# A gated cross-attention layer on one core: fewer waits in TensorE's queue, and another order of the stages within a row

**Trace summary.** The page is one execution under the profiler, slowest core; times in us unless marked ns, Lnnn a source line. Parts: engine busy times, 40 slices in busy tenths (PEclk is TensorE's granted clock), DMA queues, the critical chain, the costliest instruction groups (busy, mean ns, idle before and its releaser), DMA issues.

```text
span 827.3 us, 15268 instructions
## 1 busy us (share of the span) xinstructions
PE 749.3 (91%) x5378; PEld 684.8 (83%) x5378; DVE 612.0 (74%) x1693; ACT 568.8 (69%) x1441; POOL 258.4 (31%) x415
## 2 busy tenths in 40 slices
PE   4599899999999999999999999998999999999786
PEld 3478788888888888888889888988888898889676
DVE  5789778695978869596886959688686868869540
ACT  4487786767767676876768686775868677686631
POOL 1260333325032332413233341313333141332323
PEclk9889999999999999999999999999999999999887
DMA  7535143341523343152334326133432514333000
GB/s 231 142 79 133 28 115 91 95 117 40 139 56 99 91 117 96 50 142 58 85 91 121 91 60 146 48 93 85 114 91 71 139 43 104 74 98 91 21 13 13
DMA packets 76259, 74.67 MB, mean 90 GB/s; under 512 B 10917, under 2 KB 75142, under 8 KB 76182
## 3 DMA queue, kind: packets, MB, share of 16 engines
q1 hardware_dynamic: 75606, 73.16, 35.3%
q10 hardware_dynamic: 576, 0.52, 0.3%
HBM read 14.02 MB, written 4.19 MB: 22 GB/s over the span
## 4 chain that ended last, share of the span: by engine, by line
DVE 44%; PE 24%; ACT 17%; issue 5%; SPq 2%; DMA 1%; POOL 1%; POOLq 0%; ACTq 0%; DVEq 0%
DVE neg_max L658 9%; DVE probs L670 8%; ACT probs L763 7%; PE g_ps L833 6%; DVE pt_lo L606 6%; PE g_ps L835 6%; PE g_ps L834 5%; DVE ot_lo L606 4%; DVE inv_sums L668 3%; DVE v L582 3%; ACT xt L749 3%; ACT L763 2%; PE g_ps L880 2%; DVE q_stage L582 2%; ACT h L770 2%
## 5 line engine op out<-in xcount | busy, mean ns | idle before, releaser
L763 ACT ACTIVATE probs<-sp_ps,neg_max 128x333 f32<-128x333 f32 x256 | 138.2, 540 | 162.7 <-DVE neg_max L658 160.1
L658 DVE TENSOR_REDUCE neg_max<-sp_ps 128x1 f32<-128x333 f32 x256 | 126.0, 492 | 74.2 <-PE sp_ps L860 72.9
L867 PE MATMUL sp_ps<-ident,probs 128*128 128x128 f32 (+1 forms) x768 | 133.0, 282 | 17.8 <-DVE probs L670 16.2
L797 ACT ACTIVATE pt_hi<-sp_ps 128x384 fp32r<-128x384 f32 x256 | 124.6, 487 | 27.6 <-PE sp_ps L867 27.5
L606 DVE TENSOR_TENSOR pt_lo<-sp_ps,pt_hi 128x384 fp32r<-128x384 f32 x256 | 140.0, 547 | 1.2 <-ACT pt_hi L797 1.1
L860 PE MATMUL sp_ps<-k_full,q_full 128*128 128x334 f32 x512 | 133.4, 342 | 6.4 <-DMA q_full<-q_stage 6.4
L867 PEld LDWEIGHTS sp_ps<-ident,probs 128*128 128x128 f32 (+1 forms) x768 | 90.2, 144 | 49.5 <-DVE probs L670 41.2
L670 DVE TENSOR_SCALAR probs<-probs,inv_sums 128x333 f32<-128x333 f32 x256 | 109.3, 427 | 9.0
L880 PE MATMUL g_ps<-pt_hi,v 128*128 128x256 f32 (+1 forms) x384 | 108.7, 312 | 0.0
L880 PE MATMUL g_ps<-pt_lo,v 128*128 128x256 f32 (+1 forms) x384 | 97.9, 283 | 0.0
L503 POOL TENSOR_SCALAR neg_mean<-moments 128x3 f32<-128x3 f32 x16 | 3.1, 193 | 281.6 <-DVE moments L626 281.6
(11 more groups left out here) (124 smaller groups left out, 1986.8 us busy)
## 6 DMA issues: line engine op xcount, KB each, us to landing
q_full<-q_stage SPq DMA_DIRECT2D x252, 128.0 KB, 2.6
k_full<-k_stage SPq DMA_DIRECT2D x128, 167.0 KB, 3.0
x_in<-in_x SPq DMA_DIRECT2D x16, 256.0 KB
rows<-in_x SPq DMA_DIRECT2D x16, 256.0 KB, 3.3
out<-rows SPq DMA_DIRECT2D x32, 128.0 KB, 1.9
c_in<-in_ctx SPq DMA_DIRECT2D x16, 77.0 KB
rows<-in_L_xattn_Wkv SPq DMA_DIRECT2D x2, 512.0 KB, 5.1
wfc_in<-in_L_ffn_W_fc SPq DMA_DIRECT2D x1, 1024.0 KB, 8.6
```

Of the source, the lines that this page charges most:

```text
L658: nc.vector.tensor_reduce(neg_max[:, s % 4:s % 4 + 1], sp_ps[n % SHARED][:, 0:KEYS], AX.X, ALU.max, negate=True).then_inc(max_ready, 1)
L763: nc.scalar.activation(probs[s % 2][:, :], sp_ps[n % SHARED][:, 0:KEYS], ACT.Exp, bias=neg_max[:, s % 4:s % 4 + 1], accum_out=sums[:, s:s ...
L797: nc.scalar.activation(hi, source, ACT.Copy).then_inc(pt_hi_ready, 1)
L867: last = nc.tensor.transpose(sp_ps[n % SHARED][0:KROWS[c], c * P:(c + 1) * P], probs[n % 2][:, c * P:c * P + KROWS[c]], ident[:, :])
```

**Timings so far.**

| what | value |
|---|---|
| median of 3 runs | 828.68 us (826.01 to 832.02) |
| the profiled execution: its time, its span | 829.06 us, 827.3 us |
| TensorE (PE) busy | 749.3 us, 91% |
| VectorE (DVE) busy | 612.0 us, 74% |
| ScalarE (ACT) busy | 568.8 us, 69% |
| GpSimd (POOL) busy | 258.4 us, 31% |
| granted TensorE clock, mean | 0.979 |
| chain that ended last, by engine | DVE 44%, PE 24%, ACT 17%, issue 5% |

**Computes.**

```python
def attention(latents, ctx):                  # 16 x 256 x 256 and 16 x 77 x 256
    lat, med = _layernorm(latents, ...), _layernorm(ctx, ...)
    q = lat @ Wq                              # 8 heads of 64
    k, v = concat(lat @ Wkv, med @ Wkv)       # 333 keys
    attn = softmax((q @ k.T) * 8)             # per head, 256 x 333
    return (attn @ v) @ Wo
...
x = x + tanh(g_xattn) * attention(_layernorm(x), ctx)
x = x + tanh(g_ffn) * ffn(_layernorm(x))      # h = gelu(lin_fc(.)), 1024 wide; lin_proj(h)
# lin_*: the weight is fake-quantised to 8 bits, a LoRA term and a bias are added
```

**Modification.** In TensorE's queue each wait for a unit's probabilities (p_ready) is noted (`seen`). VectorE gives p_ready of unit n after the low parts that come before it in its order. So the two waits for pt_split of each head's step are dropped (one stays for the last units), and a wait for a bank (g_free) is left out where the bank was filled at least one step before the step of the unit last seen; its count is taken all the same. The wait for the second half of the keys moves from step 8's scores to the item K0, except in the last row. FILL has another order: LN comes a step earlier, XT moves from step 6 to 3, XS from 6 to 5, YT comes after K0, and FC stands one step later with Q0 ahead of its last part, in an odd step instead of an even one. The items of the first two rows (FIRST_ROW, SECOND_ROW) stay.

```diff
 FILL = [
-    [("PJ", -2, 0, 0), ("PJ", -2, 0, 1)],
-    [("PJ", -2, 0, 2), ("LN", 1)],
-    [("PJ", -2, 0, 3)],
-    [("PJ", -2, 1, 0), ("PJ", -2, 1, 1)],
+    [("PJ", -2, 0, 0), ("LN", 1), ("PJ", -2, 0, 1)],
+    [("PJ", -2, 0, 2)],
+    [("PJ", -2, 0, 3), ("PJ", -2, 1, 0), ("PJ", -2, 1, 1)],
+    [("PJ", -2, 1, 2), ("XT", 1)],
     [("WO", -1, 0)],
-    [("WO", -1, 1)],
-    [("XT", 1), ("XS", 1), ("PJ", -2, 1, 2)],
-    [("YT", -1), ("PJ", -2, 1, 3)],
-    [("K", 1, 0), ("K", 1, 1), ("FC", -1, 0), ("FC", -1, 1), ("FC", -1, 2), ("FC", -1, 3)],
-    [("Q", 1, 0)],
+    [("WO", -1, 1), ("PJ", -2, 1, 3), ("XS", 1)],
+    [],
+    [("K", 1, 0), ("YT", -1)],
+    [("K", 1, 1)],
+    [("FC", -1, 0), ("FC", -1, 1), ("FC", -1, 2), ("Q", 1, 0), ("FC", -1, 3)],
     [("V", 1, 0)],
+    [("K", 1, 2)],
     [("V", 1, 1)],
-    [("K", 1, 2)],
     [("K", 1, 3)],
+    [("V", 1, 2)],
     [("Q", 1, 1)],
-    [("V", 1, 2)],
 ]
 PJ_PARTS = 4
...
-            busy = {}
+            busy, seen = {}, [-B * STEPS]
 
             def settle(*ks):
+
+
 
                 for k in ks:
                     if k in busy:
-                        busy.pop(k)
-                        pe.wait_ge(g_free[k], tok.due(g_free[k]))
+                        count = tok.due(g_free[k])
+                        if busy.pop(k)[1] + 1 > seen[0]:
+                            pe.wait_ge(g_free[k], count)
 
             def settle_stages(*names):
 
                 for k in range(BANKS):
-                    if k in busy and busy[k] in names:
+                    if k in busy and busy[k][0] in names:
                         settle(k)
 
-            def take(k, name):
+            def take(k, name, step):
                 settle(k)
-                busy[k] = name
+                busy[k] = name, step
                 return k
...
                 if n % STEPS == STEPS // 2:
-                    wait_for_k(1)
+                    if n // STEPS == B - 1:
+                        wait_for_k(1)
                     wait_for_q(1)
...
             def transposes(n):
+
+
+
                 pe.wait_ge(p_ready, tok.due(p_ready))
+                seen[0] = n
...
-            def values(v_parity, head, k):
+            def values(n, v_parity, head, k):
 
                 if head == 0:
                     settle_stages("V")
-                take(k, "O")
+                take(k, "O", n)
...
                     if name == "K" and args[0] == 0:
                         pe.wait_ge(xt_split, tok.due(xt_split))
+                        if row >= 0:
+                            wait_for_k(1)
...
                     if part == PJ_PARTS - 1:
+                        busy[k] = name, n
                         last.then_inc(g_to_vector, 1)
...
                     run_scores, run_transposes, head = units(n)
-                    if head is not None:
-                        pe.wait_ge(pt_split, tok.due(pt_split))
                     if run_scores:
                         scores(n)
                     for item in fill:
                         if b == -1 and item[0] in SPLIT_ORDER:
                             pe.wait_ge(proj_w_lo, SPLIT_ORDER.index(item[0]) + 1)
-                        fill_item(item, b)
+                        fill_item(item, b, n)
                     if run_transposes:
                         transposes(n - 1)
                     if head is not None:
-                        pe.wait_ge(pt_split, tok.due(pt_split))
-                        values(parity if s >= 4 else 1 - parity, head, OUTPUT_BANK[n])
+                        if not live(n - 1):
+                            pe.wait_ge(pt_split, B * STEPS)
+                        values(n, parity if s >= 4 else 1 - parity, head, OUTPUT_BANK[n])
```

More of the change, by code:

```diff
@@ L882, in values, with fill_item @@
                 last.then_inc(o_full, 1)
-            def fill_item(item, row):
+            def fill_item(item, row, n):
                 name, rel, args, k = item
@@ L905, in fill_item @@
                         wait_for_q(0)
-                    take(k, name)
+                    take(k, name, n)
                     tiles, width, w = (2, N, wq_hl) if name == "Q" else (1, KP, wkv_hl)
@@ L975, in fill_item @@
                 elif name == "FW":
-                    n = args[0]
-                    if n == 0:
+                    w = args[0]
+                    if w == 0:
                         pe.wait_ge(ld_lora_a, 32)
-                    pe.wait_ge(quant_ready, ffn_banks[n][2])
-                    take(k, name)
+                    pe.wait_ge(quant_ready, ffn_banks[w][2])
+                    take(k, name, n)
                     for j in range(4):
-                        if n < 4:
-                            f, t = divmod(n, DT)
+                        if w < 4:
+                            f, t = divmod(w, DT)
                             raw = wfc_in[:, 4 * f + j, t * P:(t + 1) * P]
                         else:
-                            m, t = 2 * (n - 4) + j // DT, j % DT
+                            m, t = 2 * (w - 4) + j // DT, j % DT
                             raw = wpj_in[:, t, m * P:(m + 1) * P]
@@ L995, in fill_item @@
                         for i in range(2):
-                            m = 2 * (n - 4) + i
+                            m = 2 * (w - 4) + i
                             last = nc.tensor.matmul(g_ps[k][:, i * D:(i + 1) * D], lora_a[:, D + m * P:D + (m + 1) * P],
```

**Effect.** Run time went down by 2.7%.

| | before | after |
|---|---|---|
| median | 828.72 us (826.01 to 832.02, 4 runs) | 806.34 us (804.21 to 807.81, 4 runs) |
| span of the profiled execution | 827.3 us | 805.4 us |
| first WO of all starts at | 85.69 us | 92.08 us |
| 15 rows from there to the first WO of the last row | 708.17 us | 680.38 us |
| from there to the end | 33.4 us | 32.9 us |

The ratio is 0.9726 (95% interval 0.9683 to 0.9769), so the kernel became faster. The spans divide it up: 27.8 us less in the rows, 6.4 us more at the start, 0.5 us less at the end.

What follows compares the result with a forecast made beforehand. The prediction took TensorE to bound the kernel, with only 2.64 us a row to be won. Net 1.3 us a row, times 15, is 20 us: 828.7 - 20 gives 809 us, range 796 to 823.

Steps and rivals of the forecast that it cites:

- The waits: The waits dropped from TensorE's queue: nearly free, as TensorE's list has none for pt_lo; worth 0 to 3 us.
- The stretch from FC to the output projection WO: From the end of FC to the first WO, VectorE is the chain; 1.2 of 1.62 us a row come back.
- LN's move and the three PJ parts ahead of WO: Before the first WO: LN one step up and three PJ parts there help win the 1.2 us; no separate size.
- one unit and one Q part less for VectorE behind FC: Between FC and WO, VectorE does one unit (1.5 us) and one Q part (0.6 us) less, hence 1.2 us.
- The stretch from WO to FC's end: From the first WO to the next FC's end: about 0.6 us a row won at YT, about 0.5 lost to probs.
- the wait of YT for ScalarE's xt: Between WO and FC's end, YT no longer waits for xt's banks; about 0.6 us a row won.
- late probabilities: Between WO and FC's end, XS, two residuals and a PJ finish make probs late by about 0.5 us.
- The way to slower that was feared: Units 6 and 7 wait for VectorE, YT for the second residual's normalisation: 2 us a row, 839 us; slower 0.07.
- The sum: Whole kernel: net 1.3 us a row, times 15 is 20 us, from 828.7 to 809 us.
- The rows: The 15 rows: 1.3 us won in each, 20 us in all.
- The table load: ScalarE loads a table for 1.28 us after GELU, before the next exponential, which makes VectorE late before WO.

**Why the prediction was right in its time, and where it was wrong.**

**The main cause.** The gain comes from the order of the stages and not from the dropped waits. With the waits dropped and the order left, the kernel took 828.63 us against 828.47 us; with the order changed and the waits left, 807.53 us. In a steady row the order takes TensorE's time without work from 1.62 + 1.02 = 2.64 us to 0.38 + 0.57 = 0.95 us, and with 0.23 us less busy time a row takes 45.8 instead of 47.7 us. The two largest waits of a row of before are gone: the 0.91 us of the output projection WO for ot_lo (the low part of a head's output) and the 0.73 us of YT for ScalarE's xt.

**The waits were forecast as free, 0 to 3 us: right.** The trace of before had no entry for TensorE waiting for pt_lo (the low part of the transposed probabilities), and the run with the waits alone dropped has the ratio 1.0002 (0.9986 to 1.0019). A wait whose semaphore has long been reached left no trace in this kernel.

**The stretch from FC to the output projection WO was forecast to win 1.2 us a row: right in size, wrong in the reason that gave the size.** It won 1.62 - 0.38 = 1.24 us of time without work. The prediction named LN's move and the three PJ parts ahead of WO too, but took the size from one unit and one Q part less for VectorE behind FC. With just that done (the new order only from step 7 on, the late half) WO still waited 0.83 us a row for ot_lo. With the new order only in steps 0 to 6, the early half (LN a step up, three PJ parts together, XT ahead of WO), that wait was gone, though VectorE had the unit and the Q part to do as before. So what lies in the few steps right ahead of WO decides, not the load of VectorE over the whole stretch; that the size came out is luck. Which of the three early moves does it was not separated: with LN alone put back the wait stayed away, but TensorE then stood 1.41 us at XT, which also gives VectorE time.

**The stretch from WO to FC's end was forecast to win 0.1 us a row; it won 0.45.** As forecast, the wait of YT for ScalarE's xt went (0.73 us in a row of before), and late probabilities came in its place. The trace of after has 0.15 us of idle time at YT and two waits for probabilities:

```profile
421.56 0.66 PE L952 MATMUL g_ps<-ident,rows 128*128 128x128 f32 x4 [0.15 <-POOL rows L524]
422.45 0.55 PE L875 MATMUL sp_ps<-ident,probs 128*128 128x128 f32 x3 [0.23 <-DVE probs L670]
424.41 0.55 PE L875 MATMUL sp_ps<-ident,probs 128*128 128x128 f32 x3 [0.19 <-DVE probs L670]
```

So the wait for xt was worth 0.73 us and not 0.6, and the late probabilities cost 0.42 us and not 0.5. The prediction left out the wait for yt_lo at FC (0.16 us in the row of before, gone after) and gave YT no new wait. The remaining 0.13 us belong to no wait that the trace names. The way to slower that was feared, late units 6 and 7 and YT waiting for the second layer norm at 2 us a row, is there at 0.42 + 0.15 us.

**The sum missed two terms that went against each other.** The rows were to give 20 us (15 times 1.3) and gave 708.17 - 680.38 = 27.8 us: a steady row won 1.92 us, 0.35 more than forecast between WO and FC's end and 0.23 in busy time, which was not forecast to change. The start was to cost nothing and cost 6.4 us: the first output projection starts at 92.08 instead of 85.69 us. The windows from 40 to 60 us show where, before and then after (columns: window, us, busy us of PE, PEld, DVE, ACT, POOL, PEclk, DMA share, GB/s):

```profile
40.00:60.00 20.00, 19.20 (x103) 14.57 (x100) 16.67 (x41) 17.11 (x40) 14.83 (x4) 0.83 0.33 73
```

```profile
40.00:60.00 20.00, 14.10 (x63) 10.15 (x64) 13.72 (x28) 13.62 (x31) 13.43 (x4) 0.83 0.26 61
```

At the same mean clock (0.83) TensorE is busy 5.1 us less in that window. 3.69 us of it is one wait for VectorE's scaled LoRA rows (line 698), which in VectorE's queue come behind the split xt_lo, moved up by a step; another 1.41 us is a wait for probabilities. The wait of 3.69 us is seen with all orders that have XT and XS early, and is 1.0 us with the waits alone dropped or with the late half alone. The rest of the 6.4 us stands right ahead of the first WO: in the new order the transposes XT of the next row lie there (1.0 us, which the kernel before has behind that WO, so this part only changes sides), and from 80 to 90 us the granted clock was 0.83 where it was 1.00 before. What came out is 27.8 - 6.4 + 0.5 = 21.9 us in the spans, near the forecast 20 because the two misses offset each other, which is luck.

**What the prediction did not see: neither half of the new order makes the kernel faster without the other.** The kernel took 829.99 us with the early half alone, 850.93 us with the late half alone and 806.34 us with both. The early half does gain 9.2 us over 15 rows, which its start loses again; the late half loses 21.4 us there. Each half removes a wait and makes another, which the other half covers:

- WO with the early half no longer waits for ot_lo, but YT then waits 1.27 us for the second layer norm's rows. K0 ahead of YT (a late move) fills that time.
- K0 in step 7 needs the split of XT, which takes 1.6 us of ScalarE for xt, 0.8 for the high part and 0.9 of VectorE for the low part. With XT and XS in step 6 K0 waits 2.43 us a row; XT in step 3 and XS in step 5 (early moves) cover it.
- With K0 ahead of YT and FC left in its even step, FC waits 1.32 us for yt_lo, and the probabilities behind FC are waited for 0.90 us, as VectorE's normalisation takes 1.43 us beside GpSimd's subtraction for the low part of h (0.74 us before, 0.51 us with the whole change); that kernel took 843.67 us. FC one step later, with K1 and a head's values between YT and FC, covers it, and the exponential behind FC starts 2.74 instead of 3.53 us after FC's end, as no head output stands between GELU and the table load.
- XT in step 3 needs LN in step 0: with LN alone in step 1 XT waits 1.41 us a row for the normalised input and the kernel took 823.29 us.

**The table load** of 1.28 us behind GELU was read rightly as a part of the chain; it stays. The Trainium skill, page "ScalarE: Activation LUTs", section "What ACT_TABLE_LOAD costs", states about 1283 ns for the load, and a drain of about 1380 ns with it. The trace agrees on the first. It shows no time for a drain: in the kernel with K0 ahead of YT and FC in its even step, ScalarE ends a head's high part at 452.18 us, loads from 452.19, and starts the exponential at 453.49 us. So the switch cost 1.3 us here.

**What to carry to other kernels.**

In a row of stages shared by several engines, take each item that TensorE waits for, write down what must run between its maker and its use, with durations from the trace (here xt, high and low part, 3.3 us in all; the second layer norm and its residual before YT; the load behind GELU), and see that TensorE has that much other work in between; moving one item moves the wait to the next, so an order is to be judged whole and not by halves. Taking out waits that the trace never shows as a releaser gained nothing here (828.63 against 828.47 us). The first rows, whose steps hold extra work, have to be counted apart: here they took back 6.4 of 27.8 us. And an instruction moved beside one of another engine may not keep its duration: VectorE's normalisation of a unit takes 0.40 us alone and took up to 1.48 us beside GpSimd's subtraction.
